# Second layer of a two-layer GNN: 9 counted and 7 gathered tiles a pair, 3 tiles' counts prepared in the first layer

## The diff under test

In the second layer 9 tiles of a pair are counted and 7 gathered. Of the 9, 3 have their counts made while the first layer runs, from the third pair on: VectorE writes their one-hots after the messages of a group, TensorE multiplies them in nine 396-column matmuls a pair, ScalarE copies each result to SBUF, and one DMA a pair stores them in DRAM (128 x 3564 bf16). The second layer loads them back with one DMA a pair and makes the other 6 itself. The layout of the counts in SBUF is by tile, then slot. In the 98 sums the table slice (96 columns) is now the stationary operand and the counts (108 columns) the moving one; the result is features x spread nodes, so it is copied and transposed once more by TensorE before it is placed. The two groups' hidden layers share one PSUM bank.

```diff
...
 SLOTS_BANK = -(-SLOTS // 3)
 BANK_KEYS = SLOTS_BANK * SPAN
 COUNTED = 3 * BANK_KEYS
-CTILES = TILES
+GATHERED = 7
+CTILES = 2 * TILES - GATHERED
 SPREAD = CTILES * SPAN
...
+PRE = 3
+FIRST_PRE = 2
+ONLINE = CTILES - PRE
+SPOTS = (2, 0, 2, 2, 1, 2)
+ROUNDS = 3 * PRE
 KEYED = 4
 AHEAD = 2
-ADD_AT = 5
-WINDOWS_AT = TILES // 2 - 1
-PIECES = [SLOTS * t // CTILES for t in range(CTILES + 1)]
-
-
...
+WINDOWS_AT = ONLINE // 2 - 1
+ADD_AT = WINDOWS_AT + 2
+TURN_AT = WINDOWS_AT - 1
+HALVES = [(0, GATHERED // 2), (GATHERED // 2, GATHERED)]
...
+def online_tiles(i):
+    return range(CTILES) if isinstance(i, int) and i < FIRST_PRE else range(PRE, CTILES)
+
+
+def online_before(i):
+    if isinstance(i, int) and i < FIRST_PRE:
+        return CTILES * i
+    return ONLINE * i + FIRST_PRE * PRE
+
+
+def piece(i, k):
+    steps = len(online_tiles(i))
+    return range(SLOTS * k // steps, SLOTS * (k + 1) // steps)
...
+    pre_table = nc.dram_tensor("pre_table", (PAIRS, P, PRE * COUNTED), BF16).ap()
...
         counts = [space[:, 0:CTILES * COUNTED // 2].bitcast(BF16)
-                  .rearrange("p (s t n) -> p s t n", t=CTILES, n=SPAN)
+                  .rearrange("p (t s n) -> p t s n", t=CTILES, n=SPAN)
                   for space in (space_edges, space_nodes)]
...
+        staged = [space_nodes[:, u * PRE * COUNTED // 2:(u + 1) * PRE * COUNTED // 2].bitcast(BF16)
+                  .rearrange("p (t n) -> p t n", t=PRE) for u in range(2)]
...
-        counted_ps = last_bank[0:SPREAD, 0:SPLIT]
+        far_ps = [win_bank[rows_of[0], WIN:2 * WIN], win_ps[rows_of[1], :]]
+        pre_ps = [banks[0][:, 2 * BANK:2 * BANK + BANK_KEYS], last_bank[:, 0:BANK_KEYS]]
+        counted_ps = last_bank[0:SPLIT, 0:SPREAD]
+        turned_ps = win_bank[0:SPREAD, 2 * WIN:2 * WIN + SPLIT]
...
+            def pre_out(i, u):
+
+                sp.wait_ge(s_pre_staged, ROUNDS * (i - FIRST_PRE + 1))
+                sp.dma_start(pre_table[i, :, :], staged[u][:, :, :].rearrange("p t n -> p (t n)"))\
+                  .then_inc(s_pre_out, 16)
...
-                    sp.wait_ge(s_z[1][u], 16 * TILES * n)
-                    sp.dma_start(idx[u][:, :], src[4 * n + 2 * u, :, :]).then_inc(s_idx[1][u], 16)
+                    sp.wait_ge(s_z[1][u], 16 * GATHERED * n)
+                    sp.dma_start(idx[u][:, 0:GATHERED], src_gathered[2 * n + u, :, :]).then_inc(s_idx[1][u], 16)
+                    sp.wait_ge(s_counted, 2 * n + u - 1)
+                    sp.dma_start(counts[u][:, 0:PRE, :, :].rearrange("p t s n -> p (t s n)"),
+                                 pre_table[2 * n + u, :, :]).then_inc(s_pre_in[u], 16)
...
+                for t in range(GATHERED):
                     pool.indirect_dma_start(
                         out=z_split[u][:, t, :], out_offset=None, in_=table_2,
                         in_offset=bass.IndirectOffsetOnAxis(ap=idx[u][:, t:t + 1], axis=0),
...
+            def staging(i, u, spot):
+
+                first = sum(SPOTS[0:spot])
+                for r in range(first, first + SPOTS[spot]):
+                    act.wait_ge(s_pre_mm, ROUNDS * (i - FIRST_PRE) + r + 1)
+                    if r == 0 and (not isinstance(i, int) or i >= FIRST_PRE + 2):
+                        act.wait_ge(s_pre_out, 16 * (i - FIRST_PRE - 1))
+                    t, b = divmod(r, 3)
+                    act.activation(staged[u][:, t, b * BANK_KEYS:(b + 1) * BANK_KEYS],
+                                   pre_ps[(ROUNDS * u + r) % 2], ACT.Copy).then_inc(s_pre_staged, 1)
+
+            def group(i, u, j):
+
+                pre = not isinstance(i, int) or i >= FIRST_PRE
+                hidden(2 * i + j, False)
+                if j == 0 and (not isinstance(i, int) or i - 1 >= FIRST_PRE):
+                    staging(i - 1, 1 - u, 5)
+                if j == 1 and pre:
+                    staging(i, u, 2)
+                one_hot(2 * i + j, j)
+                if pre:
+                    staging(i, u, 3 * j)
+                    staging(i, u, 3 * j + 1)
+                scaled(2 * i + j, i, j)
...
 
-            def counted_out(i, u):
+            def counted_out(i):
 
                 act.wait_ge(s_counted, i - 1)
+                if not isinstance(i, int) or i >= 3:
+                    act.wait_ge(s_turned, i - 2)
+                act.activation(counted_t[:, :], counted_ps, ACT.Copy).then_inc(s_counted_t, 1)
+
+            def turned_out(i, u):
+
+                act.wait_ge(s_turned, i - 1)
                 if not isinstance(i, int) or i >= 4:
                     act.wait_ge(s_counted_win, i - 3)
-                act.activation(counted_sb[u][:, :], counted_ps, ACT.Copy).then_inc(s_counted_sb, 1)
+                act.activation(counted_sb[u][:, :], turned_ps, ACT.Copy).then_inc(s_counted_sb, 1)
 
             def counts_out(i, u):
 
-                if not isinstance(i, int) or i >= 2:
-                    counted_out(i, u)
-                for t in range(CTILES):
-                    act.wait_ge(s_counts_mm, CTILES * i + t + 1)
+                old = not isinstance(i, int) or i >= 2
+                if old:
+                    counted_out(i)
+                for k, t in enumerate(online_tiles(i)):
+                    if k == TURN_AT + 1 and old:
+                        turned_out(i, u)
+                    act.wait_ge(s_counts_mm, online_before(i) + k + 1)
                     act.activation(
-                        counts[u][:, :, t, :].rearrange("p (b s) n -> p b s n", b=3),
-                        counts_ps[t % 2][:, :, 0:BANK_KEYS].rearrange("p b (s n) -> p b s n", n=SPAN),
...
-            def weights(g, first):
-
+            def pre_counts(i, u, spot):
+
+                first = sum(SPOTS[0:spot])
+                for r in range(first, first + SPOTS[spot]):
+                    t, b = divmod(r, 3)
+                    pe.wait_ge(s_pre_keyed, (PRE + 1) * (i - FIRST_PRE) + t + 2)
+                    if not (isinstance(i, int) and i == FIRST_PRE and r < 2):
+                        pe.wait_ge(s_pre_staged, ROUNDS * (i - FIRST_PRE) + r - 1)
+                    pe.matmul(pre_ps[(ROUNDS * u + r) % 2], pre_part[u][:, t, :],
+                              pre_key[t][:, b * BANK_KEYS:(b + 1) * BANK_KEYS],
+                              start=True, stop=True).then_inc(s_pre_mm, 1)
+
+            def weights(i, u, j, first):
+
+                g = 2 * i + j
                 for q in range(2):
+                    if q == 1 and (not isinstance(i, int) or i >= FIRST_PRE):
+                        pre_counts(i, u, 3 * j)
                     pe.wait_ge(s_hid, 2 * g + q + 1)
                     if first:
...
+            def trip(i, u):
+
+
+                pre = not isinstance(i, int) or i >= FIRST_PRE
                 for j in range(2):
                     g = 2 * i + j
-                    weights(g, isinstance(i, int) and g == 0)
+                    weights(i, u, j, isinstance(i, int) and g == 0)
                     if not (isinstance(i, int) and g == GROUPS - 1):
                         hidden(g + 1, i + j, 1 - j, False)
+                    if pre:
+                        pre_counts(i, u, 3 * j + 1)
                     if not (isinstance(i, int) and g == 0):
                         pe.wait_ge(s_msg, g)
                         pe.wait_ge(s_onehot[0], g)
@@ -742,33 +873,54 @@
                         if not (isinstance(i, int) and g == 1):
                             pe.wait_ge(s_acc[0], g - 1)
                         window_sums(0, msg[1 - j], onehot[1 - j])
+                    if pre:
+                        pre_counts(i, u, 3 * j + 2)
 
...
-                if t == 0:
-                    pe.wait_ge(s_counts_out, CTILES * i)
+            def counted_sums(i, u, k):
+
+                if k == 0:
+                    pe.wait_ge(s_counts_out, online_before(i))
+                    if isinstance(i, int):
+                        if i - 1 >= FIRST_PRE:
+                            pe.wait_ge(s_pre_in[1 - u], 16 * ((i - 1) // 2))
+                    elif u == 0:
+                        pe.wait_ge(s_pre_in[1], 8 * i - 16)
+                    else:
+                        pe.wait_ge(s_pre_in[0], 8 * i - 8)
                     if not isinstance(i, int) or i >= 2:
-                        pe.wait_ge(s_counted_sb, i - 1)
-                for s in range(PIECES[t], PIECES[t + 1]):
-                    mm = pe.matmul(counted_ps, counts[1 - u][:, s, :, :].rearrange("p t n -> p (t n)"),
-                                   h_split[:, s, :],
+                        pe.wait_ge(s_counted_t, i - 1)
+                for s in piece(i, k):
+                    mm = pe.matmul(counted_ps.rearrange("d (t n) -> d t n", n=SPAN), h_split[:, s, :],
+                                   counts[1 - u][:, :, s, :],
                                    start=(s == 0), stop=(s == SLOTS - 1))
-                if t == CTILES - 1:
+                if k == len(online_tiles(i)) - 1:
                     mm.then_inc(s_counted, 1)
+
+            def turned(i):
+
```

(152 more changed lines are left out.)

195 lines of the change are left out of this document (114 added, 81 removed).

## The computation

```python
# layer 1
h = relu(layernorm(x))
w = (relu(edge_attr_32 @ W1 + b1) @ W2 + b2).reshape(e, 4, 8, 8)      # per edge
s_e, v_e = h[src, :8], h[src, 8:].reshape(e, 8, 3)
m0 = 0.25 * (einsum('ei,eio->eo', s_e * sh0, w_000)
             + C110 * einsum('eim,em,eio->eo', v_e, sh1, w_110))
m1 = 0.25 * (einsum('ei,em,eio->eom', s_e, sh1, w_011)
             + einsum('eim,eio->eom', v_e * sh0, w_101))
x = x + segment_sum([m0, m1], dst) + self_interaction(h)
# layer 2
h = relu(layernorm(x))
x = x + (1 + eps) * h + segment_sum(h[src], dst)
```

## The kernel as it stood

| | |
|---|---|
| median of 3 runs | 3170.29 us (3169.69 to 3171.22) |
| the profiled execution | 3174.14 us, span 3172.4 us, mean granted TensorE clock 0.979 |
| PE (matmul) busy | 2501.8 us (79%) |
| PE weight load busy | 1896.6 us (60%) |
| DVE (VectorE) busy | 2558.5 us (81%) |
| ACT (ScalarE) busy | 2123.8 us (67%) |
| POOL (GpSimd) busy | 2344.2 us (74%) |
| chain that ended last | POOL 36%, issue 28%, DVE 12%, DMA 11%, PE 6%, ACT 3% |
| HBM | read 79.98 MB, written 5.63 MB |

### Its profile

One profiled execution on the slowest core, in us unless ns is written; L12 is line 12 of the kernel. 1 busy time (PEld: TensorE's weight loads), 2 busy tenths in 40 slices (PEclk: granted clock), 3 DMA queues, 4 the chain that ended last, 5 costly groups with the idle time before them and its releaser, 6 DMA issues.

```text
span 3172.4 us, 77165 instructions
## 1 busy us (share of the span) xinstructions
PE 2501.8 (79%) x21047; PEld 1896.6 (60%) x21048; DVE 2558.5 (81%) x5142; ACT 2123.8 (67%) x4663; POOL 2344.2 (74%) x2388
## 2 busy tenths in 40 slices
PE   5777777777777777777777777668889888988888
PEld 4555555555555555555555555447677766767777
DVE  7988888888888888888888888867667766766676
ACT  4666666666666666666666666468888887888885
POOL 7777777777777777777777777577777777777774
PEclk9999999999999999999999999789999999999998
DMA  3111111111111111111111111111111111111111
GB/s 99 28 28 28 26 28 28 28 29 26 28 28 28 28 28 27 28 28 28 28 28 28 27 28 28 29 33 19 19 19 19 18 19 18 19 19 19 18 19 31
DMA packets 177934, 86.14 MB, mean 27 GB/s; under 512 B 112463, under 2 KB 176272, under 8 KB 177552
## 3 DMA queue, kind: packets, MB, share of 16 engines
q0 software_dynamic: 75264, 45.11, 8.5%
q1 hardware_dynamic: 102642, 40.70, 5.0%
HBM read 79.98 MB, written 5.63 MB: 27 GB/s over the span
## 4 chain that ended last, share of the span: by engine, by line
POOL 36%; issue 28%; DVE 12%; DMA 11%; PE 6%; ACT 3%; POOLq 2%; DVEq 2%; ACTq 1%; SPq 0%
POOL z_split L421 19%; POOL z_split L468 16%; DMA z_split<-table,idx 10%; DVE space_edges L1047 5%; DVE space_edges L1040 4%; PE win_bank L650 3%; ACT space_keys L537 3%; DVE space_edges L1032 1%; POOLq L446 1%; PE banks L726 1%; PE last_bank L767 1%; DVEq L995 1%; DVEq L953 0%; PE banks L791 0%; ACTq L522 0%
## 5 line engine op out<-in xcount | busy, mean ns | idle before, releaser
L421 POOL DMA_INDIRECT z_split<-table,idx x1568 | 1488.4, 949 | 505.3 <-issue 471.7
L468 POOL DMA_INDIRECT z_split<-table,idx x784 | 813.6, 1038 | 253.0 <-issue 235.2
L726 PE MATMUL banks<-w_sb,space_edges 128*128 128x256 f32 x3136 | 762.4, 396 | 210.6 <-DVE space_edges L1047 207.8
L537 ACT ACTIVATE space_keys<-z_split,sh 128x24 f32<-128x24 f32 x1568 | 342.9, 301 | 736.2 <-DMA z_split<-table,idx 732.6
L726 PEld LDWEIGHTS banks<-w_sb,space_edges 128*128 128x128 f32 x3136 | 578.3, 194 | 368.8 <-ACT space_edges L514 148.7
L650 PE MATMUL win_bank<-onehot,space_keys 128*32 128x128 f32 x3136 | 381.7, 275 | 276.1 <-issue 265.6
L791 PE MATMUL banks<-space_keys,is_part 128*128 128x396 bf16 x2352 | 529.8, 335 | 25.1 <-POOL h_split L440 17.7
L650 PEld LDWEIGHTS win_bank<-onehot,space_keys 128*32 128x32 f32 x3136 | 328.3, 111 | 364.8 <-issue 363.8
L603 ACT ACTIVATE space_nodes<-banks 128x1188 bf16<-128x1188 f32 x392 | 429.5, 1165 | 109.8 <-PE banks L791 109.8
L603 ACT ACTIVATE space_edges<-banks 128x1188 bf16<-128x1188 f32 x392 | 429.1, 1163 | 101.4 <-PE banks L791 93.7
L522 ACT ACTIVATE space_edges<-neg_iota,neg_loc 128x128 f32<-128x128 f32 x1568 | 477.6, 392 | 0.4 <-DVE fallback_rows L944 0.4
(11 more groups left out here) (124 smaller groups left out, 2138.6 us busy)
## 6 DMA issues: line engine op xcount, KB each, us to landing
z_split<-table,idx POOLq DMA_INDIRECT x2352, 2.3
space_keys<-in_edge_t SPq DMA_DIRECT2D x196, 128.0 KB, 2.0
idx<-in_src SPq DMA_DIRECT2D x294, 4.0 KB
sh<-in_sh SPq DMA_DIRECT2D x196, 16.0 KB
table<-h_split SPq DMA_DIRECT2D x5, 384.0 KB, 2.3
x_nm<-in_x SPq DMA_DIRECT2D x1, 1568.0 KB, 6.3
table<-space_nodes SPq DMA_DIRECT2D x1, 1568.0 KB, 5.1
out_nodes<-x_nm SPq DMA_DIRECT2D x6, 240.0 KB, 2.0
```

The lines of the kernel that those rows point to most:

```text
L421: pool.indirect_dma_start(out=z[j][:, t, :], out_offset=None, in_=table_dram, in_offset=bass.IndirectOffsetOnAxis(ap=idx[j][:, t:t + 1], a ...
L468: pool.indirect_dma_start(out=z_split[u][:, t, :], out_offset=None, in_=table_2, in_offset=bass.IndirectOffsetOnAxis(ap=idx[u][:, t:t + 1] ...
L537: act.activation(z_v[:, t // 4, :, t % 4, :], z[j][:, t, 0:3 * MUL].rearrange("p (m i) -> p m i", m=3), ACT.Copy, scale=sh_sb[j][:, t, 0:1 ...
L726: mm = pe.matmul(w_ps[q][:, t, :], hid[q][:, t * P:(t + 1) * P], w2_sb[:, :], start=True, stop=True)
```

## Forecast, written ahead of the run

It took GpSimd's gathers to set the pace of both layers. From 3170 us, minus 118 us in the second layer plus 50 us in the first, it predicted 3102 us, range 3035 to 3175 us.

## Measured

The edit cost 3.3% of the run time.

The changed kernel takes 3276.55 us (median of 4, 3270.17 to 3284.03) against 3170.76 us before in the same runs: a ratio of 1.0333, 95% interval 1.0309 to 1.0358. It is 3.3% slower; I had forecast 3102 us.

A forecast was written before the change was run, and what follows sets the result against it.

The forecast's parts named there:

- The load of 0.9 MB a pair should hide: Second layer: loading the prepared counts, 0.9 MB a pair, was expected to hide behind other work, with no time added.
- One gather less: Second layer: GpSimd saves 1.35 us a pair, taking it from 10.8 to 9.6 or 9.7 us, 118 us in all.
- TensorE, put at 9.3 to 9.5 us a pair: Second layer: with fewer count matmuls, wider sums and a transpose, TensorE was to stay about equal to GpSimd's 9.5 us.
- Terms of the first layer: First layer: VectorE's new one-hots and lengthened gathers together cost 0.5 us a pair, 50 us in all.
- the term for VectorE arriving late at the products that free a gather buffer: First layer: 1.1 us new work a group exceeds 0.76 us idle, delaying VectorE; some 30 us of the 50.
- the other term: First layer: gathers lengthened beside VectorE's new writes, 1037 ns against 948, adding 0.2 us a pair or 20 us.
- The way to the other side: First layer: waits of nine small count steps add up, 1.4 us a pair, 135 us, giving 3187 us; slower given 0.12.

## Looking back

### Why the prediction was wrong

**The main cause of the loss.** The second layer loads two things per pair on SyncE's queue: 3.5 KB of indices for the gathers, and 891 KB of prepared counts, which must wait until the counted sums that use the same buffer are done. The change puts the indices of the next pair behind that wait and behind that load. So gathers whose indices need only a free buffer start after TensorE has ended the counted sums, and the indices then land 3.7 to 4.4 us after their request. GpSimd waited 62.4 of 300 us for them, TensorE then 49.1 us for the rows, and a pair took 11.6 us. With nothing altered but the order of the requests, the indices ahead of the wait, the kernel took 3078.85 us, 198 us less than the changed kernel's 3276.55 and 2.9% less than before. With the indices ahead of the load but still behind the wait it took 3170.45 us. With order and wait kept and only the load cut to 24 bytes a partition it took 3107.86 us. So neither the wait alone nor the 0.9 MB alone is the cause; it is the large load, held back by a wait, ahead of a small urgent one.

**"The load of 0.9 MB a pair should hide": this step failed.** The sum had the second layer at -118 us and nothing for the load; that layer took 76 us more than before. I had judged the load by its size and never asked what stands behind it in its queue. The load does hide with the indices ahead of it and of its wait: the kernel then moved 113 GB/s in the second layer and was at its fastest. The trace before could have warned: SyncE had one load a pair there, waiting only for the gathers' buffer (281.8 us of waiting in 300). The diff put a wait for TensorE between two such loads, and that closed a loop from the counted sums through indices, gathers, landing and window sums back to the counted sums, 23.57 us for two pairs, where GpSimd alone needs about 19 (14 gathers at 1.36 us each with its gap, from the run with the indices ahead of the wait).

**Terms of the second layer.** One gather less was to take a pair from 10.8 to 9.6 or 9.7 us. With the indices ahead of the wait a pair took 9.6 us (940.5 us from the first to the last gather, over 98), so the size of the gain was right: 1062.7 - 940.5 = 122 us, forecast 118. It was hidden by the loop. TensorE, put at 9.3 to 9.5 us a pair, did not set the pace: in that run it was busy 276 of 300 us, in which about 31.6 pairs passed (221 gathers by 7), 8.7 us a pair. The sums with 108 moving columns took a mean of 209 ns in the overlapped records, as those with 96 had (208 to 209), so the wider stream costs nothing that shows; the added transpose took 0.25 us a pair.

**Terms of the first layer.** I gave 50 us; it was 28.6. VectorE took the new work out of idle time: its busy time rose from 434.5 to 472.0 of 500 us (17.6 to 19.4 us a pair, by 24.7 and 24.4 pairs in them), its wait for gathered rows fell from 37.3 to 7.3, and GpSimd's wait for VectorE only rose from 6.7 to 8.8. So the term for VectorE arriving late at the products that free a gather buffer, some 30 us of the 50, hardly came: all idle time before the layer's gathers grew by 3.8 us (505.3 to 509.1). Nearly all of the 28.6 us is the other term, gathers lengthened beside VectorE's new writes, put at 0.2 us a pair or 20 us: they grew from 949 to 965 ns on average, 16 ns x 1568 = 25 us. The gathers beside the wide one-hots (128 x 1188, bf16 from f16) are the long ones, a mean of 1.06 us and up to 1.31 where the others take 0.94, and with these one-hots cut to 12 columns the mean was 953 ns and the layer 20 us shorter. The page "SBUF — State Buffer" of the Trainium skill, section "SBUF: two separate sides", says that VectorE in a two-port mode locks GpSimd out of writing the descriptors of its DMAs; the trace agrees in that the gathers beside these VectorE writes are the ones that grow, though which mode ran is not recorded.

**The way to the other side.** I had named one, waits of the small count steps adding up in the first layer (3187 us). It did not come. The kernel was slower for a reason in the layer where I had seen only gain.

**The clock.** The granted clock, a mean over stretches in which TensorE had 2.4 GHz or 1.2 GHz, fell from 0.99 to between 0.88 and 0.95 in the second layer, while TensorE stood idle before the window sums for about 3 us at a time in some stretches, and once, between 2600 and 2900 us, for 5.5 us. It came back to 0.99 in each of the three runs that requested or landed the indices earlier. It lengthened the loop: the seven window matmuls took 0.59 us at the full clock and up to 0.98 after these waits, and from them to the end of the counted sums 6.5 us passed in one turn of the loop, against 4.9 with the small load. It is a consequence that feeds the cause; how many of the 198 us are its share was not isolated.

**What the size of the load does beside the order.** With the load cut to 24 bytes a partition and the indices still behind the wait, the kernel took 3107.86 us, so 169 of the 198 us go with the size of the load although the wait stays. In the changed kernel that size acts through the place behind it, not by slowing gathers: its gathers on the chain still landed after 2.27 to 2.52 us. Once the indices came ahead of the load, gathers flew beside it and landed after 4.86 us in place of 2.43, and this collision is the main difference seen between the chains of the 3170.45 us and the 3107.86 us; that it makes up those 63 us is argued, not shown. But with the full load and the indices ahead of the wait it was faster still, 3078.85 us. The page "DMA: Bandwidth & Descriptors" of the Trainium skill, section "Queues, rings and completion order", says that requests of one issuing engine share its rings and are taken up in order there, and that each DMA engine goes round the queue rows packet by packet. The first would put the indices after the load, and the trace agrees (3.9 us against 1.6 to 1.8); the second would slow a gather in another queue by sharing and not by order, which fits 4.86 us, though no run here separates the two.

### What to carry to other kernels

When a diff adds a load with a wait to a queue that another stage's small requests use, list the queue's requests in order and ask for each what it now stands behind: a 3.5 KB request behind a wait for TensorE and a load of 891 KB cost 6% here. Put requests that depend only on a free buffer ahead of those that wait for a late engine, and check that no loop closes through the queue. If after a change no engine is full and the clock has fallen, look first at what the request queue waits for.

### What was unexpected of the hardware

- A load of 891 KB (128 rows of 7 KB) made a 3.5 KB load right behind it on the same queue land 3.7 to 4.4 us after its request; just ahead of it 1.56 us, and behind a small one 1.78 us.
- With such a load in flight beside it, the landing of a gather on the chain went from 2.43 to 4.86 us, while GpSimd's own time for a gather did not grow (in both runs with the full load and the indices moved ahead, a mean of 1037 ns over the second layer; before, 1038).
- From 2489 to 2657 us of the changed kernel TensorE waited 2.99 to 3.40 us for rows before its window sums, every 24 us, and the seven window matmuls then took 0.98 us in place of 0.59. Around one of these waits (window sums at 2608.76 us) the granted clock was 1.00 from 2604 to 2607 us, 0.50 (1.2 GHz) from 2610 to 2614 us and 1.00 again (2.4 GHz) from 2615 to 2630 us. With the indices ahead of the load but behind the wait, these waits were 0.6 to 2.2 us but for one of 2.9 (2600 to 2900 us), the matmuls took 0.59 us and the clock was 0.99.
